# Cutting the first x tiles into pieces, and turning the gate on TensorE in place of a DMA

### What is the reference?

```python
xn = layernorm(x)                       # x: 4 x 2048 x 4096
q, k, v = xn@wq+bq, xn@wk+bk, xn@wv+bv  # 32 query heads, 8 key/value heads of 128
s = softmax(rope(q) @ rope(k).T / sqrt(128)) @ v
w = sparsemax(xn @ W_router.T + b_router)             # 8 experts
base = xn @ W_base.T + b_base
g = silu(base + sum_e w_e * (xn @ lora_A[e]) @ lora_B[e])   # rank 16
out = x + s * g
```

### What does the change do?

The first five x tiles are loaded in four pieces of 1024 columns with a semaphore each, and the statistics of a piece start when it has landed. The normalization of every tile is written in two halves, and the turning of a tile waits for the half that it reads; a value product waits for ScalarE's copies group by group. The identity comes over SyncE's queue in f32 and is cast on VectorE; the other constants are loaded after the third tile has been turned. The order of turning and value products for the first tiles is another. The gate chunk goes to one of three buffers `yft`, is turned by four TensorE transposes in the unit's last step into half of bank 7, and ScalarE copies it to `yc`. In the last head the gate's fills are one step earlier.

```diff
-    spread(... (0, 10, 24, 38) ... (10, 24, 38, 52) ...)
+    spread(... (0, 9, 23, 37) ... (9, 23, 37, 51) ...)
...
+        yps = bank[7][:, 256:512]
...
 gpsimd, x_load(t):
+                if t < NPT:                       # NPT = 5
+                    for q in range(4):
+                        e.dma_start(out=xs[t % 3][:, 1024 * q:1024 * q + 1024],
+                                    in_=xb[128 * t:128 * t + 128, 1024 * q:1024 * q + 1024]).then_inc(s_xp[t][q], 16)
+                else:
+                    e.dma_start(out=xs[t % 3], in_=xb[128 * t:128 * t + 128, :]).then_inc(s_x[t % 3], 16)
...
             x_load(0)
-            e.dma_start(out=c_id[:], in_=i128).then_inc(s_id, 16)
-            e.dma_start(out=c_m32[:], in_=m32).then_inc(s_m32, 16)
             x_load(1)
...
 sync:
+            e.dma_start(out=id32, in_=i128).then_inc(s_id, 16)
+            e.wait_ge(s_tr, 12)
+            e.dma_start(out=m32f, in_=m32).then_inc(s_m32, 16)
             e.dma_start(out=c_bq[:], in_=bq2).then_inc(s_cst, 16)
...
-                for g in GATE_Y.get(st, ()):
-                    e.wait_ge(s_y, g + 1)
-                    if g >= 1:
-                        e.wait_ge(s_yt, 16 * g)
-                    if g >= 4:
-                        e.wait_ge(s_avf, g - 3)
-                    e.dma_start_transpose(out=ych[g % 4].rearrange("p (t c) -> p t c", c=128), in_=yfeat).then_inc(s_yt, 16)
...
 vector:
                 for i in range(8):
+                    if t < NPT and i % 2 == 0:
+                        e.wait_ge(s_xp[t][i // 2], 16)
                     e.bn_stats(bst[:, 6 * i:6 * i + 6], x[:, 512 * i:512 * i + 512])
...
-                e.tensor_scalar(x, x, rsd, nmr, ALU.mult, ALU.add).then_inc(s_xn, 1)
+                e.tensor_scalar(x[:, :2048], x[:, :2048], rsd, nmr, ALU.mult, ALU.add).then_inc(s_xn, 1)
+                e.tensor_scalar(x[:, 2048:], x[:, 2048:], rsd, nmr, ALU.mult, ALU.add).then_inc(s_xn, 1)
...
 vector, finish(u):
-                e.wait_ge(s_yt, 16 * (GATE_OF[(h, b)] + 1))
+                e.wait_ge(s_yc, u + 1)
...
 vector, gate_y(g):
-                if g >= 1:
-                    e.wait_ge(s_yt, 16 * g)
-                e.scalar_tensor_tensor(out=yfeat, in0=tbuf, scalar=1.0, in1=ubuf,
+                if g >= 3:
+                    e.wait_ge(s_yt, g - 2)
+                e.scalar_tensor_tensor(out=yft[g % 3], in0=tbuf, scalar=1.0, in1=ubuf,
...
 scalar, after the exponential of step n:
+                if n % 16 == 15 and 0 <= n < 64 * NH:
+                    u = n // 16
+                    e.wait_ge(s_yt, u + 1)
+                    if u >= 1:
+                        e.wait_ge(s_avf, u)
+                    e.copy(yc, yps.bitcast(BF16)).then_inc(s_yc, 1)
...
 tensor, turn(t):
-                e.wait_ge(s_xn, t + 1)
                 for i in range(4):
+                    if i % 2 == 0:
+                        e.wait_ge(s_xn, 2 * t + i // 2 + 1)
...
 tensor, value(t, k, n):
-                e.wait_ge(s_tev, 4 * t + 4)
...
                 for fc in range(32):
+                    if fc % 8 == 0:
+                        e.wait_ge(s_tev, 4 * t + fc // 8 + 1)
...
             turn(0)
+            turn(1)
             value(0, 0, 1)
-            turn(1)
             value(1, 0, 1)
+            turn(2)
+            value(2, 0, 1)
             value(0, 1, 1)
-            turn(2)
             value(1, 1, 1)
...
 tensor, the norm product of chunk r:
+                    if n >= 16:
+                        e.wait_ge(s_yc, n // 16)
+                    norms = r + 1
                     e.matmul(bank[7][:, 0:16], c_m32[:], part[:, 16 * (r % 2):16 * (r % 2) + 16],
                              start=True, stop=True).then_inc(s_nrm, 1)
...
 tensor, after the fills and the norm product of step n:
+                if n >= 0 and n % 16 == 15:
+                    u = n // 16
+                    e.wait_ge(s_y, GATE_OF[(u // 4, u % 4)] + 1)
+                    e.wait_ge(s_nmax, norms)
+                    if u >= 1:
+                        e.wait_ge(s_yc, u)
+                    for i in range(4):
+                        mm = e.transpose(yps.bitcast(BF16)[:, 128 * i:128 * i + 128], yft[u % 3][:, 128 * i:128 * i + 128], c_id[:])
+                    mm.then_inc(s_yt, 1)
```

More of the change, by code:

```diff
@@ L18 @@
 NT = 16
+NPT = 5
 RSC = 0.08838834764831843
@@ L65, in plan @@
             for b in range(4):
-                spread([f0 + b], list(range(base + (0, 10, 24, 38)[b], base + (10, 24, 38, 52)[b])))
+                spread([f0 + b], list(range(base + (0, 9, 23, 37)[b], base + (9, 23, 37, 51)[b])))
         f0 += n
@@ L171, in build_nc @@
         exps = [b16(32256 + 1024 * i, 512) for i in range(4)]
-        ych = [b16(36352 + 1024 * i, 512) for i in range(4)]
+        yft = [b16(36352 + 1024 * i, 512) for i in range(3)]
+        yc = b16(39424, 512)
         turned, wide, wideT = b16(44544, 512), f32(45568, 32), f32(45696, 32)
@@ L175, in build_nc @@
         xo = [f32(46592, 512), f32(48640, 512)]
-        yfeat = b16(50688, 512)
         hwT = b16(51712, 2048)
         kt = [b16(55808, 2048), b16(59904, 2048)]
+        yps = bank[7][:, 256:512]
         wv4 = b16(0, 16384).rearrange("p (k fc c) -> p k fc c", k=4, c=128)
@@ L186, in build_nc @@
         sdv, rsd, nmr = f32(60616, 1), f32(60620, 1), f32(60624, 1)
+        id32, m32f = f32(51200, 128), f32(61952, 128)
         htok = b16(59904, 2048)
@@ L196, in build_nc @@
         s_x = [sem("s_x0"), sem("s_x1"), sem("s_x2")]
+        s_xp = [[sem(f"s_xp{t}_{q}") for q in range(4)] for t in range(NPT)]
         s_wv = [sem(f"s_wv{i}") for i in range(4)]
@@ L200, in build_nc @@
         s_out = [sem("s_out0"), sem("s_out1")]
-        s_yt = sem("s_yt")
         s_tr, s_v, s_lg, s_fill, s_s, s_av = sem("s_tr"), sem("s_v"), sem("s_lg"), sem("s_fill"), sem("s_s"), sem("s_av")
-        s_prt = sem("s_prt")
+        s_prt, s_yt = sem("s_prt"), sem("s_yt")
         s_nrm, s_htr = sem("s_nrm"), sem("s_htr")
         s_fev = [sem("s_fev0"), sem("s_fev1")]
+        s_yc = sem("s_yc")
         s_sd, s_tev, s_exp, s_sq, s_t, s_hwT = sem("s_sd"), sem("s_tev"), sem("s_exp"), sem("s_sq"), sem("s_t"), sem("s_hwT")
-        s_ini, s_var, s_xn, s_vadd, s_lev, s_hw = sem("s_ini"), sem("s_var"), sem("s_xn"), sem("s_vadd"), sem("s_lev"), sem("s_hw")
+        s_ini, s_idc, s_mc, s_var, s_xn, s_vadd, s_lev, s_hw = sem("s_ini"), sem("s_idc"), sem("s_mc"), sem("s_var"), sem("s_xn"), sem("s_vadd"), sem("s_lev"), sem("s_hw")
         s_rope, s_nmax, s_bq, s_y, s_avf, s_res = sem("s_rope"), sem("s_nmax"), sem("s_bq"), sem("s_y"), sem("s_avf"), sem("s_res")
@@ L220, in x_load @@
             def x_load(t):
-                e.dma_start(out=xs[t % 3], in_=xb[128 * t:128 * t + 128, :]).then_inc(s_x[t % 3], 16)
+                if t < NPT:
[4 more added lines that the diff above has]
+                    e.dma_start(out=xs[t % 3], in_=xb[128 * t:128 * t + 128, :]).then_inc(s_x[t % 3], 16)
             def wv_load(k):
@@ L305, in vadd @@
                                 bvrow.rearrange("p (k c) -> p k c", c=128), ALU.add).then_inc(s_vadd, 1)
+            e.wait_ge(s_id, 16)
+            e.tensor_copy(c_id[:], id32).then_inc(s_idc, 1)
             for t in range(NT):
                 x = xs[t % 3]
-                e.wait_ge(s_x[t % 3], 16 * (t // 3 + 1))
+                if t >= NPT:
+                    e.wait_ge(s_x[t % 3], 16 * (t // 3 - (NPT - 1 - t % 3) // 3))
                 for i in range(8):
+                    if t < NPT and i % 2 == 0:
+                        e.wait_ge(s_xp[t][i // 2], 16)
                     e.bn_stats(bst[:, 6 * i:6 * i + 6], x[:, 512 * i:512 * i + 512])
@@ L318, in _ @@
                 e.drain()
-                e.tensor_scalar(x, x, rsd, nmr, ALU.mult, ALU.add).then_inc(s_xn, 1)
+                e.tensor_scalar(x[:, :2048], x[:, :2048], rsd, nmr, ALU.mult, ALU.add).then_inc(s_xn, 1)
+                e.tensor_scalar(x[:, 2048:], x[:, 2048:], rsd, nmr, ALU.mult, ALU.add).then_inc(s_xn, 1)
                 if t == 4:
+                    e.wait_ge(s_m32, 16)
+                    e.tensor_copy(c_m32[:], m32f).then_inc(s_mc, 1)
                     vadd(0)
@@ L368, in finish @@
             def finish(u):
-                h, b = u // 4, u % 4
                 e.wait_ge(s_av, 16 * (u + 1))
-                e.wait_ge(s_yt, 16 * (GATE_OF[(h, b)] + 1))
+                e.wait_ge(s_yc, u + 1)
                 e.wait_ge(s_xl[u % 2], 16 * (u // 2 + 1))
@@ L381, in finish @@
                                                 in0=bank[3 + i // 2][:, 256 * (i % 2):256 * (i % 2) + 128],
-                                                scalar=rz[:, i:i + 1], in1=ych[b][:, 128 * i:128 * i + 128],
+                                                scalar=rz[:, i:i + 1], in1=yc[:, 128 * i:128 * i + 128],
                                                 op0=ALU.mult, op1=ALU.mult)
@@ L545, in turn @@
                 if t == 0:
-                    e.wait_ge(s_id, 16)
```

(24 more changed lines are left out.)

### What did one profiled run look like?

How to read it: one execution, slowest core, us unless ns; L and a number is a source line. 1 busy time by engine, 2 the same in 40 slices (tenths; PEclk the granted TensorE clock), 3 DMA queues, 4 the chain that set the end, 5 groups by cost and what they waited for, 6 DMA issues and landing times.

```text
span 1692.7 us, 35001 instructions; the slowest of 8 cores (1690.3 to 1692.7 us)
## 1 busy us (share of the span) xinstructions
PE 1647.1 (97%) x11808; PEld 924.9 (55%) x11808; DVE 689.8 (41%) x1836; ACT 892.6 (53%) x1333; POOL 87.1 (5%) x193
## 2 busy tenths in 40 slices
PE   2899999999999999999999999999999999999998
PEld 2755754555555555555555555555555555555555
DVE  4688265242443333333524242424424242424242
ACT  2344014554556565644556565544556565656566
POOL 1000000000000000000000000000000000000000
PEclk9999999999999999999999999999999999999999
DMA  9965612222222222222222323232232222232311
GB/s 149 159 107 94 110 25 38 61 55 51 48 58 58 58 58 58 58 51 52 56 58 48 69 47 65 52 80 46 49 61 55 61 55 61 55 61 55 61 33 45
DMA packets 62923, 106.62 MB, mean 63 GB/s; under 512 B 38688, under 2 KB 38688, under 8 KB 55456
## 3 DMA queue, kind: packets, MB, share of 16 engines
q0 software_dynamic: 8784, 62.13, 22.4%
q1 hardware_dynamic: 53968, 42.24, 9.1%
HBM read 141.32 MB, written 16.78 MB: 93 GB/s over the span
## 4 chain that ended last, share of the span: by engine, by line
PE 92%; DMA 4%; DVE 2%; issue 1%; DVEq 0%; POOL 0%; ACT 0%; ACTq 0%; POOLq 0%
PE pb L626 31%; PE pb L622 27%; PE pb L638 14%; PE pb L654 13%; PE pb L563 5%; DMA ar<-wvp 2%; PE pb L601 2%; DMA ar<-xb 2%; PE pb L554 1%; DVE ar L311 0%; DVE ar L422 0%; DVE part L425 0%; DVE ar L366 0%; DVE ar L399 0%; ACT ar L511 0%
## 5 line engine op out<-in xcount | busy, mean ns | idle before, releaser
L511 ACT ACTIVATE ar<-pb,cneg 128x512 bf16<-128x512 f32 x1024 | 701.4, 687 | 585.3 <-PE pb L654 578.7
L626 PE MATMUL pb<-xnt,ar 128*128 128x512 bf16 x2560 | 636.8, 379 | 0.0
L622 PE MATMUL pb<-xnt,ar 128*128 128x512 bf16 x2048 | 527.3, 379 | 0.0
L638 PEld LDWEIGHTS pb<-vt,ar 128*128 128x128 bf16 x4096 | 301.1, 98 | 202.3 <-issue 1.3
L654 PE MATMUL pb<-ar 128*128 128x512 bf16 x1024 | 388.0, 379 | 0.5 <-ACT ar L511 0.5
L626 PEld LDWEIGHTS pb<-xnt,ar 128*128 128x128 bf16 x2560 | 249.9, 98 | 248.4
L638 PE MATMUL pb<-vt,ar 128*128 128x129 bf16 x4096 | 378.5, 220 | 0.4 <-ACT ar L511 0.4
L622 PEld LDWEIGHTS pb<-xnt,ar 128*128 128x128 bf16 x2048 | 200.4, 98 | 191.7
L563 PE MATMUL pb<-ar,xnt 128*128 128x128 bf16 (+1 forms) x896 | 118.9, 295 | 12.8 <-DMA ar<-wvp 8.7
L422 DVE STREAM_TRANSPOSE ar<-ar 128x512 bf16<-128x512 bf16 x80 | 56.9, 711 | 156.7 <-ACT ar L533 156.2
L375 DVE RECIPROCAL rz<-pb 128x2 f32<-128x2 f32 x128 | 15.2, 160 | 255.8 <-PE pb L638 255.8
(11 more groups left out here) (68 smaller groups left out, 671.2 us busy)
## 6 DMA issues: line engine op xcount, KB each, us to landing
ar<-wblk POOLq DMA_DIRECT2D x36, 1056.0 KB, 10.6
ar<-xb POOLq DMA_DIRECT2D x16, 1024.0 KB, 11.0
ar<-xr SPq DMA_DIRECT2D x64, 256.0 KB, 2.7
out<-ar SPq DMA_DIRECT2D x64, 256.0 KB, 2.0
ar<-wvp POOLq DMA_DIRECT2D x4, 1024.0 KB, 29.7
ar<-law POOLq DMA_DIRECT2D x1, 1088.0 KB, 9.8
ar<-ar SPq DMA_TRANSPOSE x64, 2.7
ar<-cosf POOLq DMA_DIRECT2D x1, 512.0 KB, 15.9
```

The costliest lines, as they stand in the source:

```text
L511: e.activation(exps[n % 4], bank[n % 3][:], AF.Exp, bias=cneg[:, u % 8:u % 8 + 1], scale=RSC).then_inc(s_exp, 1)
L622: mm = e.matmul(ps[:], wt[:, 128 * j:128 * j + 128], xn4[:, b, j, :] if j < 32 else hwT[:, 512 * b:512 * b + 512], start=j == 0, stop=j == 32)
L626: mm = e.matmul(ps[:], wt[:, 128 * j:128 * j + 128], xn4[:, b, j, :], start=j == 0, stop=j == 31)
L638: mm = e.matmul(bank[3 + k // 2][:, 256 * (k % 2):256 * (k % 2) + 129], exps[m % 4][:, 128 * k:128 * k + 128], vt4[:, i, u // 16, 0:129], ...
```

### How long did it take before?

| what | before |
|---|---|
| times, median of three (lowest to highest) | 1851.94 us (1695.13 to 1957.29) |
| the profiled execution, its time / span of its slowest core | 1694.6 us / 1692.7 us |
| TensorE busy, mean granted clock of that core | 97%, 0.996 |
| ScalarE / VectorE / GpSimd busy | 53% / 41% / 5% |
| chain that ended last: TensorE / DMA / VectorE | 92% / 4% / 2% |
| DMA transposes of the gate | 64, 2.7 us to landing |
| share of the DMA engines in 20:40, 40:60, 60:80 us | 1.02, 1.01, 0.98 |
| the same in 800:900 us | 0.29 |

### Did it help?

Slower: a run takes 1.5% more time than it did.

The changed kernel takes 1722.3 us (median of three executions, 1720.05 to 1723.05), 1.48% more than before (ratio 1.0148, 95% interval 1.0098 to 1.0199). Executions in which one die ran at a lower clock are left out of this; the interval is wide because one of the two executions of before that remained took 1711.68 us. Nine later ones took 1694.2 to 1696.7 us with a median of 1694.8 us, and against that the change costs 27 us or 1.6%.

What follows compares the result with a forecast made beforehand. TensorE was taken to bound the kernel after the loads: 1694.6 + 14.3 (transposes) + 5 (waits) - 2 (start) = 1712 us, stated as 1709 us since some waits may hide, range 1696 to 1720, 0.9% slower.

Steps and rivals of the forecast that it cites:

- That TensorE bounds the main loop: After the loads, TensorE sets the length: work entering its queue in the main loop lengthens the program, work leaving DMA shortens nothing.
- 64 x 4 transposes at 0.056 us, 14.3 us: Main loop, 64 output blocks per core: four added 128-column TensorE transposes each, at 0.056 us, add 14.3 us.
- 12 waits behind a norm product: In 12 of 64 blocks the new transposes wait for VectorE's maximum in a shared bank: some 0.4 us each, 5 us.
- The start gives back about 2 us: Before the main loop: the split normalization (0.7 us) and constants leaving the queue's front (1 to 2 us) take 2 off the sum.
- earlier first tiles don't help: At the start: pieces bring first tiles forward, but TensorE's steady work begins with the uncut sixth x tile, at 74.7 us.
- constants that leave the front: At the start, in the DMA queue: constants no longer loaded first give back, by estimate, 1 to 2 us.
- the split normalization: At the start: normalizing the sixth x tile in halves gives back half of 1.36 us, 0.7 us.
- Since some of the 5 may hide, I say 1709.: Final figure: the sum of 1712 us lowered to 1709 us, as part of the 5 us of waits may hide.
- The strongest other side: At the start: sixth tile lands some 20 us earlier through earlier issue and faster pieces, about 1690 us; no chance of its own.

### Why was the prediction wrong?

The kernel became slower, as forecast, and mostly for the reason forecast, but by 27 us and not by 14, and the time lies above the range of 1696 to 1720 us. The main cause, shown by putting the gate's part alone into the kernel before, is the turning of the gate on TensorE: it lengthens the part behind the start by 24.2 us (from 1504.1 to 1528.3 us, mean of the cores), and that kernel took 1717.6 us. The new start alone took 1698.1 us, 3.2 us more than before. Two steps of the prediction failed, by about as much: the start, which was to give back 2 us and cost 3.2, because the pieces were put at nothing; and the 12 waits of the transposes for VectorE, put at 5 us, which cost 9 to 9.5. A further 3 us had been taken off the sum without a row.

**That TensorE bounds the main loop, so that the DMA transposes cost nothing and whatever enters TensorE's queue costs its full time: right.** No matmul group of the main loop stood idle for more than 1.0 us in all, before or after, but for the new transposes with their 7.8 us. The sum below leaves no room for a gain from the 64 DMA transposes that went. With every gate transpose issued twice, the part behind the start grew by a further 14.1 us.

**64 x 4 transposes at 0.056 us, 14.3 us: right.** Four hold TensorE for 0.22 us. A single one is recorded as 0.219 us long, and taking that would have given 56 us: here the time from start to start counts. The Trainium skill, page "TensorE: Matmul & The Clock Gate", section "Part 4: PE-mode transpose", gives about 275 ns for one 128x128 bf16 transpose in a kernel and 390 ns in isolation. The recorded 219 ns is nearer to that than the 0.056 us by which a back-to-back transpose delays the next matmul here; for this kernel's time the measurement decides.

**12 waits behind a norm product (a small matmul whose result VectorE reduces to a maximum), at 0.4 us each, 5 us: the mechanism right, the size half of what it was.** This step failed. In 12 of the 64 blocks the transposes wait for that maximum, as the two share a PSUM bank. The prediction took the time from the product's start to the end of VectorE's maximum (0.52 us) and put "some 0.4 us" of it down as new idleness, where its own rows gave 0.49 (0.52 less the 0.03 us after which the next matmul had followed). It also left out what follows: in the changed kernel's trace the maximum ended at 366.21 us and the transposes began at 366.47, 0.26 us later, so that 0.80 us passed from the product to the first transpose, where the next matmul had followed after 0.03 us. The 12 blocks average 0.82 us; 12 x 0.79 = 9.5 us. With the transposes one step earlier, away from the norm products, the waits were gone and the part behind the start fell by 9.1 us, the time to 1711.4 us.

**The start gives back about 2 us: wrong in sign.** This step failed too. The prediction had rightly said that the sixth x tile, behind a full DMA queue, holds back TensorE's steady work, and that earlier first tiles don't help. It then took 1 to 2 us for constants that leave the front (an estimate without a row) and 0.7 us for the split normalization, and nothing for the pieces. Both gains are there: late constants bring the sixth tile forward by 2.5 to 2.9 us, and half a normalization takes 0.82 us rather than 1.36. But cutting five tiles into pieces put it back by 5.1 to 5.5 us: to 79.5 us where all constants were loaded early, against 74.0 in the kernel before, and to 76.6 us where they were late, against 71.5 with whole tiles. From 10 to 70 us all packets of a core together moved 166.5 GB/s in the kernel before, 165.4 with whole tiles in the new start, and 160.8 with the pieces; those of the queue with the tiles and the value weights alone moved 160.8, 163.1 and 153.9 (bytes of the packets that start in that time over 60 us, mean of the cores). In both the engines were full, by the windows of the slowest core in the kernel before and, in the second listing, with the new start alone (us, PE, PEld, DVE, ACT and POOL busy with counts, granted clock, DMA share, GB/s):

```profile
20.00:40.00 20.00, 10.01 (x96) 9.62 (x96) 11.15 (x20) 7.75 (x9) 2.14 (x4) 1.00 1.02 169
40.00:60.00 20.00, 16.11 (x257) 15.61 (x258) 11.40 (x20) 4.42 (x7) 0.54 (x1) 0.91 1.01 170
```

```profile
20.00:40.00 20.00, 10.03 (x119) 9.74 (x117) 12.51 (x23) 6.86 (x10) 5.30 (x10) 0.77 1.04 157
40.00:60.00 20.00, 16.24 (x224) 16.08 (x223) 8.70 (x16) 7.69 (x9) 1.07 (x2) 0.81 1.07 159
```

A full share at 157 to 159 GB/s, where before had 169 and 170: the pieces keep the engines busy for longer with the same bytes. The packets in the traces say by how much. Up to 75 us one of 8 KB took its DMA engine 0.81 us on average with whole tiles, and one of 2 KB, a quarter of a tile's row, 0.24 us with pieces, so four of them 0.96 us. For five tiles of 128 rows on 16 engines that makes 5 x 128 x 0.15 / 16 = 6 us, an estimate close to the 5.1 to 5.5 us measured (the 8 KB packets include the value weights'). Why a quarter of a row takes more than a quarter of the time was not tried.

**The slowest core.** The landings of the sixth tile also spread, from within 1.2 us before to within 7.5 us, and the time is that of the slowest core: its router products (the first step behind the start) begin 4.4 us later than before, the mean core's only 1.3 us. With pieces the spread was 2.5 to 7.5 us in five kernels, with whole tiles 1.2 to 2.9 us in three, one execution each: larger with the pieces, but it varies much. And the new start has a wait that the prediction did not have: VectorE adds the value bias ahead of the sixth tile's statistics, and on five of eight cores these began later than the landing for it, by 0.7 to 2.2 us with the start alone. On its slowest core TensorE had been idle for 4.91 us before the value products in question, with no wait in the profile; the kernel before has no such gap of over 0.8 us. On the seven cores that have one, TensorE went on 1.3 to 1.6 us after a packet of the DMA queue that the profile calls "instruction" had ended, which would fit instructions that came late beside the full queue; no run tried it.

**"Since some of the 5 may hide, I say 1709."** The prediction's own sum was 1712 us. No row supported the 3 us taken off, and the matmuls of that loop had next to no idle time in which a wait could hide. With the terms as measured the sum closes: 1694.6 + 14.1 + 9.5 + 0.7 (not assigned; the earlier fills of the last head and ScalarE's copies were not run apart) + 3.2 = 1722.1 us, where 1722.3 was measured. Of the 13 us between 1709 and that, the 3 us taken off, 4.5 us of the waits and 5.2 us of the start make up nearly all.

**The strongest other side, 1690 us because the sixth tile comes earlier:** its first condition came true, the load was issued 5.2 us earlier; the second, that the queue moves the pieces faster, is the opposite of what was measured.

### What carries over to other kernels?

Moving work from an idle DMA queue to the engine that bounds the kernel costs its full start-to-start time there, even where a single instruction is tiny; and where the moved work shares a PSUM bank with a small product, look in which step the two meet, since a round trip from TensorE over VectorE and back cost 0.8 us each time and one step's distance made it free. Size such a wait from the start of the first matmul to the start of the one that waits, not to the end of the work in between. Before cutting loads into pieces to start earlier, find the last load that the steady stage needs: here the queue was full until then, and the pieces made that load land 5 us later.

### What did the runs show of the hardware?

Small constants loaded beside a full queue of large transfers came in very late. The 256 KB of the value bias landed 16.3 us after their issue in the kernel before (at the very start), 24.6 us beside pieces and 39.3 us beside whole tiles, from the rows of the issues with the new start alone, in pieces and then with whole tiles (slowest core):

```profile
ar<-bvr SPq DMA_DIRECT2D x1, 256.0 KB, 24.6
```

```profile
ar<-bvr SPq DMA_DIRECT2D x1, 256.0 KB, 39.3
```

The Trainium skill, page "DMA: Bandwidth & Descriptors", section "Queues, rings and completion order", says that each DMA engine takes turns between the queues that have work, a packet at a time. That would fit: the packets of the queue with the tiles took 0.32 us on average with pieces and 0.74 us with whole tiles (on the slowest core, up to 75 us), and beside the longer ones the constants waited longer. Whether this is the mechanism was only argued; the profile lists a transfer row by row, and no run shows whether such a row is a packet in the sense of the Trainium skill or varied the number of the constants' packets. In this kernel the late constants were a trap that the pieces happened to hide: in the changed kernel the row came at 67 to 71 us, ahead of the sixth tile, and with whole tiles at 84 to 86 us it set the start.
